# ScalarE magnitudes with a running bf16 maximum, and reordered attention, diagonals and first FFN tiles, in a layer of eight cores

### What is the reference?

```python
xn = _layernorm(x)                                 # 4096 x 1024 per core
# s: chunks of 64 tokens, real FFT along the chunk (33 frequencies)
#  - 4 lowest: block-causal attention on real and imaginary part, 16 heads, 4 KV heads
#  - 29 highest: depthwise causal conv (7 taps), gelu, 1024x1024 product, gate
#  - inverse FFT
s = _L0_attn_ref(xn, ...)
def block_quant(v, m_bits=3, bk=32):               # blocks of 32 along K share a scale
    amax = jnp.max(jnp.abs(vb), axis=-1, keepdims=True)
    e = jnp.floor(jnp.log2(jnp.maximum(amax, tiny)))
    scale = jnp.exp2(e - m_bits)
    return jnp.round(vb / scale) * scale
h = gelu(block_quant(xn) @ block_quant(w_fc).T + b_fc)      # 4096 x 4096
g = _silu(block_quant(h) @ block_quant(w_proj).T + b_proj)
x = x + s * g
```

### What does the change do?

- ACT makes `|h|` (times 1 - 2^-9) in bf16 after each gelu step, three buffers in turn (`act_ab`). DVE keeps a running maximum of these 512-wide rows in bf16 (`dve_ab`), in place of the four reductions over fp32 `h_t`. The scale of h is then worked out on bf16.
- ACT normalises x for the FFN (`act_xn`) ahead of its quantisation on DVE.
- In attention DVE does both parts of the weight quantisation before the next maximum. The diagonals are made by DVE (real part) and ACT (imaginary part), not by POOL.
- At the start, PE waits for one constant alone before the FFT, and the weights on the POOL queue wait for the fourth load of x.
- Around the first FFN tiles: `WpjT` is loaded from the POOL queue, x subtiles 2 and 3 are loaded earlier and quantised within fc of tile 0, their transposes use psB, and the rest of h of tile 0 is quantised within fc of tile 1. Subtile 0 is quantised one step later.

```diff
@@ -210,15 +216,15 @@
 
     es_f = ExitStack()
     WfcT = sb("WfcT", (128, 16 * 2048), BF16, es_f)
-    gap = sb("gap", (128, 256), F32, es_f)
     WpjT = sb("WpjT", (128, 16 * 2048), BF16, es_f)
     h_t = sb("h_t", (128, 32 * TT), F32, es_f)
     hq_t = sb("hq_t", (128, 32 * TT), BF16, es_f)
-    acc_t = sb("acc_t", (128, 512), F32, es_f)
+    ab_t = sb("ab_t", (128, 3 * 512), BF16, es_f)
+    acc_t = sb("acc_t", (128, 512), BF16, es_f)
+    rsb_t = sb("rsb_t", (128, 256), BF16, es_f)
     scb_t = sb("scb_t", (128, 256), BF16, es_f)
     am32 = sb("am32", (128, 32), F32, es_f)
-    sc32 = sb("sc32", (128, 32), F32, es_f)
-    rs32 = sb("rs32", (128, 32), I32, es_f)
+    sc32 = sb("sc32", (128, 32), BF16, es_f)
     xa_t = sb("xa_t", (128, 1024), F32, es_f)
     xi_t = sb("xi_t", (128, 1024), BF16, es_f)
     xqT_t = sb("xqT_t", (128, 8 * TT), BF16, es_f)
...
@@ -342,13 +349,13 @@
     def tok3(ap, w):
         return ap.rearrange("p (t k) -> p t k", k=w)
 
-    NCST = 11
+    NCST = 10
 
 
     def sync_program(e):
         e.dma_start(out=quarter(xt, 0), in_=x_h[0:128, :]).then_inc(x_ld[0], 16)
+        e.dma_start(out=Fp.ap(), in_=Fp_h).then_inc(fp_ld, 16)
         e.dma_start(out=quarter(xt, 1), in_=x_h[128:256, :]).then_inc(x_ld[1], 16)
-        e.dma_start(out=Fp.ap(), in_=Fp_h).then_inc(cst_ld, 16)
         e.dma_start(out=quarter(xt, 2), in_=x_h[256:384, :]).then_inc(x_ld[2], 16)
         e.dma_start(out=quarter(xt, 3), in_=x_h[384:512, :]).then_inc(x_ld[3], 16)
...
@@ -383,19 +390,15 @@
             store_wu(e, n)
         load_x(e, 0)
         load_x(e, 1)
+        load_x(e, 2)
         e.wait_ge(wq_st[0], 16 * NSEQ // 2)
         e.wait_ge(wq_st[1], 16 * NSEQ // 2)
         e.wait_ge(t_y, NSUB)
-        for b in range(4):
-            e.dma_start(out=WpjT.ap()[:, 8192 * b:8192 * b + 8192].rearrange(
-                "p (u x) -> p u x", u=4), in_=wpj_s[4 * b:4 * b + 4].rearrange(
-                "u p x -> p u x")).then_inc(wp_ld, 16)
         e.dma_start(out=bpj_t.ap(), in_=bpj_h).then_inc(cst_ld, 16)
         e.wait_ge(ss_st[0], 16 * NSUB // 2)
         e.wait_ge(ss_st[1], 16 * NSUB // 2)
+        load_x(e, 3)
         load_sx(e, 0)
-        load_x(e, 2)
-        load_x(e, 3)
         for i in range(NT):
             if i + 2 < NT:
...
@@ -462,21 +466,18 @@
         load_w(e, pwr.ap(), pwrT_h, D, pw_ld)
         e.wait_ge(t_gate, 1)
         load_w(e, pwi.ap(), pwiT_h, D, pw_ld)
-        e.wait_ge(cst_ld, 16 * NCST)
-        e.wait_ge(t_ot, 8)
-        for comp in range(2):
-            for dblk in range(8):
-                for j in range(KS):
-                    c = dblk + 8 * (j + KS * comp)
-                    last = e.tensor_scalar(dwdg_ap(comp, j, dblk), I128b.ap(),
-                                           dw_t.ap()[:, c:c + 1], None, op0=AluOpType.mult)
-                last.then_inc(p_dw, 1)
         for n in range(NSUB):
             e.wait_ge(s_s2, n + 1)
             e.dma_start(out=s_s[128 * n:128 * n + 128, :], in_=half(s_ring, n)) \
                 .then_inc(ss_st[n % 2], 16)
         e.wait_ge(ss_st[0], 16 * NSUB // 2)
         e.wait_ge(ss_st[1], 16 * NSUB // 2)
+        e.wait_ge(wq_st[0], 16 * NSEQ // 2)
+        e.wait_ge(wq_st[1], 16 * NSEQ // 2)
+        for b in range(4):
+            e.dma_start(out=WpjT.ap()[:, 8192 * b:8192 * b + 8192].rearrange(
+                "p (u x) -> p u x", u=4), in_=wpj_s[4 * b:4 * b + 4].rearrange(
+                "u p x -> p u x")).then_inc(wp_ld, 16)
 
 
...
@@ -621,7 +622,10 @@
         if n >= 2:
             e.wait_ge(s_conv, n - 1)
         if g == 0:
-            e.wait_ge(p_dw, z + 1)
+            if comp == 0:
+                e.wait_ge(v_dw, dblk + 1)
+            else:
+                e.wait_ge(s_dw, dblk + 1)
         if g >= 1 and z == 0:
             e.wait_ge(s_wev, 5 * g)
         L = NL[comp]
...
@@ -678,9 +682,10 @@
         last.then_inc(t_y, 1)
 
     def tensor_program(e):
-        e.wait_ge(cst_ld, 16 * NCST)
+        e.wait_ge(fp_ld, 16)
         for n in range(NSUB):
             pe_dft(e, n)
+        e.wait_ge(cst_ld, 16 * NCST)
         pe_qkv(e)
         pe_gate(e)
         pe_scores(e, 0)
...
@@ -734,6 +739,10 @@
                                wqs(n)[:, 128 * z:128 * z + 128], I128b.ap())
         last.then_inc(t_wtr, 1)
 
+
+    def xtr_ps(n):
+        return psB.ap() if n in (2, 3) else psA.ap()
+
     def pe_xtr(e, n):
         e.wait_ge(v_xq, n + 1)
         a = n % 2
@@ -741,8 +750,12 @@
             e.wait_ge(s_wev, 16)
         if n == 1:
             e.wait_ge(v_h, 31)
+        if n == 2:
+            e.wait_ge(v_h, 32)
+            e.wait_ge(s_s2, NSUB)
+        ps = xtr_ps(n)
         for s in range(8):
-            last = e.matmul(psA.ap()[:, 1024 * a + 128 * s:1024 * a + 128 * s + 128],
+            last = e.matmul(ps[:, 1024 * a + 128 * s:1024 * a + 128 * s + 128],
                             xi_t.ap()[:, 128 * s:128 * s + 128], I128b.ap(),
                             start=True, stop=True)
         last.then_inc(t_xtr, 1)
...
@@ -769,7 +782,7 @@
         if c == 0 and i >= 1:
             e.wait_ge(v_u, 2 * i)
         if c == 0 and i == 0:
-            e.wait_ge(s_s2, NSUB)
+            e.wait_ge(s_xev, 4)
             e.wait_ge(wp_ld, 64)
         e.wait_ge(v_hq, 4 * i + c + 1)
         wp4 = WpjT.ap().rearrange("p (c j n) -> p c j n", c=16, n=64)
@@ -784,7 +797,6 @@
 
     def pe_ffn(e):
         pe_fc(e, 0)
-        e.wait_ge(s_gelu, 16)
         pe_xtr(e, 2)
         pe_xtr(e, 3)
         for i in range(NT):
...
@@ -857,33 +870,29 @@
             dve_w(e, 3 * n + part)
 
     def dve_xq(e, n):
-        e.wait_ge(xa_ld, 16 * (n + 1))
-        e.tensor_scalar(xa_t.ap(), xa_t.ap(), mean_t.ap()[:, n:n + 1],
-                        rstd_t.ap()[:, n:n + 1], op0=AluOpType.subtract,
-                        op1=AluOpType.mult)
-        e.drain()
+        e.wait_ge(s_xn, n + 1)
         e.tensor_reduce(am32.ap(), blk3(xa_t.ap()), axis=AX.X, op=AluOpType.max,
                         apply_absolute_value=True)
         dve_scales32(e)
         if n >= 1:
             e.wait_ge(t_xtr, n)
         xi = xi_t.ap().bitcast(I16)
-        e.tensor_tensor(blk3(xi), blk3(xa_t.ap()), bc32(rs32.ap().bitcast(F32)),
+        e.tensor_tensor(blk3(xi), blk3(xa_t.ap()), bc32(am32.ap()),
                         op=AluOpType.mult).then_inc(v_xfree, 1)
         e.drain()
         e.tensor_tensor(blk3(xi_t.ap()), blk3(xi), bc32(sc32.ap()),
                         op=AluOpType.mult).then_inc(v_xq, 1)
 
-    def dve_amax(e, i, c):
-        a = acc_t.ap()
-        e.wait_ge(s_gelu, 16 * i + 4 * c + 4)
-        src = h_t.ap()[:, 2048 * c:2048 * c + 2048].rearrange("p (t k) -> p k t", k=TT)
-        e.drain()
-        e.tensor_reduce(a[:, 0:256] if c == 0 else a[:, 256:512], src, axis=AX.X,
-                        op=AluOpType.max, apply_absolute_value=True)
-        if c in (1, 2):
-            e.drain()
-            e.tensor_tensor(a[:, 0:256], a[:, 0:256], a[:, 256:512], op=AluOpType.max)
+    def abp(m):
+        return ab_t.ap()[:, 512 * (m % 3):512 * (m % 3) + 512]
+
+
+    def dve_ab(e, i, q):
+        m = 16 * i + q
+        e.wait_ge(s_ab, m + 1)
+        e.drain()
+        e.tensor_tensor(acc_t.ap(), abp(m - 1) if q == 1 else acc_t.ap(), abp(m),
+                        op=AluOpType.max).then_inc(v_ab, 1)
 
     def dve_hscales(e):
         a = acc_t.ap()
...
@@ -891,11 +900,11 @@
         e.scalar_tensor_tensor(a[:, 0:256], a[:, 0:256], TINY, a[:, 256:512],
                                op0=AluOpType.max, op1=AluOpType.max)
         e.drain()
-        e.tensor_scalar(a[:, 256:512].bitcast(I32), a[:, 0:256].bitcast(I32), EXPMASK, None,
+        e.tensor_scalar(a[:, 256:512].bitcast(I16), a[:, 0:256].bitcast(I16), 0x7F80, None,
                         op0=AluOpType.bitwise_and)
         e.drain()
         e.tensor_scalar_mul(scb_t.ap(), a[:, 256:512], 0.125)
-        e.tensor_scalar(a[:, 0:256].bitcast(I32), a[:, 256:512].bitcast(I32), -1.0, RS_K,
+        e.tensor_scalar(rsb_t.ap().bitcast(I16), a[:, 256:512].bitcast(I16), -1.0, RS_KH,
                         op0=AluOpType.mult, op1=AluOpType.add)
         e.drain()
 
...
@@ -941,20 +950,23 @@
             .then_inc(v_out, 1)
 
     def dve_ffn(e):
-        dve_xq(e, 2)
-        e.wait_ge(cst_ld, 16 * (NCST + 1))
-        e.tensor_scalar_mul(bpj_t.ap(), bpj_t.ap(), 0.5)
-        for c in range(4):
-            dve_amax(e, 0, c)
+        for q in range(1, 16):
+            dve_ab(e, 0, q)
+            if q == 2:
+                dve_xq(e, 2)
+            if q == 9:
+                dve_xq(e, 3)
+            if q == 13:
+                e.wait_ge(cst_ld, 16 * (NCST + 1))
+                e.tensor_scalar_mul(bpj_t.ap(), bpj_t.ap(), 0.5)
         dve_hscales(e)
         dve_hq(e, 0, 0)
-        dve_xq(e, 3)
-        for c in range(1, 4):
-            dve_hq(e, 0, c)
         for i in range(NT):
             for q in range(16):
-                if i + 1 < NT and q % 4 == 3:
```

(79 more changed lines are left out.)

### Where does the old version spend its time?

One profiled execution on the slowest core, in us unless ns is written; L12 is line 12 of the kernel. 1 busy time (PEld: TensorE's weight loads), 2 busy tenths in 40 slices (PEclk: granted clock), 3 DMA queues, 4 the chain that ended last, 5 costly groups with the idle time before them and its releaser, 6 DMA issues.

```text
span 1675.6 us, 23346 instructions; the slowest of 8 cores (1669.8 to 1675.6 us)
## 1 busy us (share of the span) xinstructions
PE 1350.7 (81%) x8667; PEld 847.6 (51%) x8672; DVE 1221.1 (73%) x1224; ACT 515.8 (31%) x1001; POOL 121.9 (7%) x187
## 2 busy tenths in 40 slices
PE   0338456699999847399999999999999999999964
PEld 0224233255454426267657657656756755765721
DVE  2556779176878331878888888888889889889852
ACT  2782332134343213123213313313312322321300
POOL 1120009900000000000000000000000000000000
PEclk9998558599999968699999999999999999999987
DMA  9879235054656647002122122112112112112212
GB/s 187 210 218 200 86 113 168 9 183 167 218 180 232 220 143 260 18 26 73 39 91 80 46 77 89 51 64 89 51 64 89 63 52 101 56 47 89 76 51 75
DMA packets 50159, 182.27 MB, mean 109 GB/s; under 512 B 5400, under 2 KB 7808, under 8 KB 45952
## 3 DMA queue, kind: packets, MB, share of 16 engines
q1 hardware_dynamic: 38160, 152.47, 27.5%
q0 software_dynamic: 11888, 28.31, 7.2%
HBM read 141.96 MB, written 50.33 MB: 115 GB/s over the span
## 4 chain that ended last, share of the span: by engine, by line
PE 49%; DVE 19%; DVEq 10%; DMA 7%; POOL 5%; ACT 3%; issue 3%; SPq 3%; ACTq 0%; POOLq 0%
PE psA L761 19%; PE psB L779 12%; POOL dwdg L471 5%; DVEq L864 5%; PE psA L632 4%; DVE acc_t L882 3%; PE psA L656 3%; PE psB L656 3%; DMA xa_t<-x 3%; DMA xt<-x 3%; DVE xi_t L871 2%; DVE am L865 2%; DVE hq_t L907 2%; DVE xi_t L874 2%; DVE s_t L931 1%
## 5 line engine op out<-in xcount | busy, mean ns | idle before, releaser
L779 PE MATMUL psB<-WpjT,hq_t 128*128 128x512 bf16 x2048 | 470.2, 391 | 14.7 <-DVE th_t L925 14.7
L761 PE MATMUL psA<-xqT_t,WfcT 128*128 128x256 bf16 x4096 | 454.6, 274 | 3.6 <-ACT xqT_t L1220 2.8
L761 PEld LDWEIGHTS psA<-xqT_t,WfcT 128*128 128x128 bf16 x4096 | 402.7, 98 | 56.1 <-issue 4.3
L779 PEld LDWEIGHTS psB<-WpjT,hq_t 128*128 128x128 bf16 x2048 | 204.4, 100 | 262.8 <-issue 43.0
L1230 ACT ACTIVATE h_t<-psA,bfc_t 128x256 f32<-128x256 f32 x512 | 214.5, 471 | 313.4 <-PE psA L761 304.0
L882 DVE TENSOR_REDUCE acc_t<-h_t 128x256 f32<-128x2048 f32 x64 | 235.9, 3687 | 54.4 <-ACT h_t L1230 51.6
L907 DVE TENSOR_TENSOR hq_t<-h_t,acc_t 128x2048 int16<-128x2048 f32 x64 | 146.5, 2289 | 40.7 <-PE psB L779 38.5
L1220 ACT CAST xqT_t<-psA 128x512 bf16<-128x512 f32 x64 | 34.4, 589 | 352.3 <-PE psA L745 352.3
L835 DVE TENSOR_REDUCE wam<-wst 128x64 f32<-128x2048 f32 x32 | 94.5, 2952 | 0.5 <-issue 0.5
L471 POOL TENSOR_SCALAR dwdg<-I128b_sb,dw_t 128x128 bf16<-128x128 bf16 x112 | 80.7, 759 | 99.0 <-PE psB L591 99.0
L911 DVE TENSOR_TENSOR hq_t<-hq_t,scb_t 128x2048 bf16<-128x2048 int16 x64 | 78.4, 1225 | 6.2 <-issue 0.4
(11 more groups left out here) (131 smaller groups left out, 1373.9 us busy)
## 6 DMA issues: line engine op xcount, KB each, us to landing
xt<-x SPq DMA_DIRECT2D x32, 512.0 KB, 4.3
wst<-wpjP SPq DMA_DIRECT2D x16, 1024.0 KB, 5.6
wst<-wfcP SPq DMA_DIRECT2D x16, 1024.0 KB, 5.7
s_s<-s_ring POOLq DMA_DIRECT2D x32, 512.0 KB, 3.6
xa_t<-x SPq DMA_DIRECT2D x32, 512.0 KB, 3.6
s_t<-s_s SPq DMA_DIRECT2D x32, 512.0 KB, 4.6
x_t<-x SPq DMA_DIRECT2D x32, 512.0 KB, 5.6
out<-s_t SPq DMA_DIRECT2D x32, 512.0 KB, 2.6
```

The lines of the kernel that those rows point to most:

```text
L761: last = e.matmul(psA.ap()[:, 512 * (q % 4) + TT * r: 512 * (q % 4) + TT * r + TT], WfcT.ap()[:, 1024 * t + 128 * s:1024 * t + 128 * s + 128],
L779: last = e.matmul(bankB(2 * a + nh), hq_t.ap()[:, TT * t + 128 * a:TT * t + 128 * a + 128], wp4[:, 8 * nh:8 * nh + 8, t, :], start=(t == 0 ...
```

### How long did it take before?

| what | value |
|---|---|
| time, median of 3 executions | 1679.96 us (1678.6 to 1717.7) |
| time of the profiled execution | 1676.96 us |
| its span, slowest core | 1675.6 us (cores: 1669.8 to 1675.6) |
| PE busy | 1350.7 us, 81% |
| DVE busy | 1221.1 us, 73% |
| ACT busy | 515.8 us, 31% |
| POOL busy | 121.9 us, 7% |
| L761, matmuls of fc (16 tiles) | 454.6 us busy |
| L779, matmuls of the projection (16 tiles) | 470.2 us busy |
| L745, transposes of quantised x | 22.0 us busy |
| L882, DVE maximum over h_t, x64 | 235.9 us busy, 3687 ns each |
| L1230, ACT gelu, x512 | 214.5 us busy |
| L1220, ACT copy of 128x512, x64 | 34.4 us busy, 589 ns each |
| L861, DVE normalises x, x32 | 25.8 us busy, 807 ns each |

### What happened to the run time?

Change in run time: -8.0%.

The changed kernel took 1546.08 us (median of 4 executions) against 1679.57 us for the kernel before (4 executions): ratio 0.9203, 95% interval 0.9182 to 0.9224, so 133 us or 8% less. One execution of each kernel was slow (1717.7 and 1580.1 us; in the latter the four cores of one die showed a granted clock of 0.91 to 0.92 and not 0.94), and the ratios here leave such slow executions out. The profiled execution took 1546.99 us; its slowest core spans 1545.3 us.

The account below looks back on a forecast made before the run. PE was taken to set the FFN's pace, held up by late DVE. Gains of 50 (tiles), 25 (first tiles), 32 (diagonals), 10 (attention), 5 (start) and 5 us (later x) sum to 127: 1680 to 1553 us, 8 in 10 within 1525 to 1598.

Parts of the forecast that it names:

- The FFN tiles: FFN: PE runs without a break at about 57.5 us per tile, saving 3.6 us over 14 tiles, 50 us.
- What made DVE early: FFN: four reductions of 3687 ns and two normalisations of 807 ns delay x; about 16 us per tile leaves DVE.
- Later x quantisation in group 3 gives 5 us: Convolution group 3: quantising x later saves 5 us.
- The first tiles: First FFN tiles, before fc of tile 1: nearly all of a single 25.9 us wait goes, 25 us.
- The diagonals: Before the convolution: POOL's 80.7 us on the path, split over two faster engines, costs some 10 us; gain counted 32 us.
- Attention: Attention: PE waits 39.8 us for normalised output; the new order frees perhaps 10 us.
- The start: Start of kernel: PE's 34.9 us wait mostly hides loads that go on, so the gain is 5 us.
- The strongest way to the other side: FFN: ACT's magnitudes stretch fc to 66 us tiles, 15 lose 75 us, total 1678 us; within 2% given 0.05.

### Why was the prediction right in its sum, and wrong in two of its steps?

The prediction was 1553 us within 1525 to 1598; measured were 1546.08 us. The main cause of the gain is that PE, which sets the pace of the FFN, no longer runs dry once in every tile: 58.6 of the 130.3 us of the profiled spans lie in the stretch of 14 FFN tiles, in which PE's wait for quantised x went from 36.3 to 0.2 us. The second cause is that POOL's 80.7 us of diagonals left the path: 34 us of the time came back when they alone were made by POOL again. That the sum, 127 us, came within 4 us of the gain of the spans is partly luck. Three terms (tiles, diagonals, first tiles) were too small by 15.9 us together; against them stood two that were too large by 10.3 us (start, later quantisation of x) and 3.7 us that were lost in stretches it left out.

**The FFN tiles: expected 50 us, measured 58.6.** The prediction took DVE's lateness for the cause, and PE at about 57.5 us per tile once it was gone; PE alone needs 56.5. It measured the slow quarter of the projection, 8.0 us, against a quarter of the mean projection, 7.35 us, a mean that already includes the long quarters; at full rate it is 6.9. 36 us of the gain are the wait itself. The rest, 22 us, is mostly the granted clock: behind twelve of the thirteen waits of 2.7 to 3.3 us it averaged 0.81 to 0.87 over a quarter of the projection, which then took 8.0 to 8.6 us and not 6.9, together 18.6 us. A run shows it: in the kernel before with 12 extra matmuls in the gap these quarters ran at full rate, its 14 tiles took 18.8 us less, and the whole 1664.1 us against 1681.0.

**What made DVE early: the step that failed.** The prediction credited "four reductions of 3687 ns and two normalisations of 807 ns" together. They do not add. With the normalisation back on DVE a tile stays at 56.5 us: the new maximum alone brings nearly the whole gain of the tiles (all but 1.5 us of waits in 14 of them). With only the old fp32 maximum back on DVE a tile takes 57.9 us, so the normalisation alone goes two thirds of the way from the mean of 60.7 us ((880.5 - 30.5) / 14, with fc of tile 1 taken off) to 56.5: it halves the wait, from 36.3 to 17.3 us over 13 tiles, and behind the shorter wait the quarter runs at full rate again. Either one takes the clock's cost away and a good part of the same wait, and the second finds little left. Nor did all four reductions stand ahead of that x: DVE waited for the gelus of ACT before the first and the third of a tile, and only the last two, 7.4 us, lie on the chain to it. In one tile of the timeline of DVE before:

```profile
888.12 3.67 DVE L882 TENSOR_REDUCE acc_t<-h_t 128x256 f32<-128x2048 f32 x1 [2.14 <-ACT h_t L1230]
...
897.13 3.73 DVE L882 TENSOR_REDUCE acc_t<-h_t 128x256 f32<-128x2048 f32 x1
...
902.09 3.67 DVE L882 TENSOR_REDUCE acc_t<-h_t 128x256 f32<-128x2048 f32 x1 [0.72 <-ACT h_t L1230]
...
911.59 3.69 DVE L882 TENSOR_REDUCE acc_t<-h_t 128x256 f32<-128x2048 f32 x1
```

Moving the normalisation to ACT was even a loss: the changed kernel without it took 1536.8 us, 9 us less than with it.

**"Later x quantisation in group 3 gives 5 us": wrong for this kernel.** The stretch from the last convolution to fc of tile 0 grew from 76.8 to 79.2 us. The later place itself was worth what was forecast, or nearly: with DVE normalising in it the stretch took 72.9 us, 3.9 less than before. ACT's part in it then cost 6.3 us, which the prediction had at nothing. ACT normalises in its program order, and there it waited 18.9 us for the load of x with the copy behind it for which PE then waited 17.2 us. The wait for the load was not removed; it was moved from DVE, behind which PE had waited 21.8 us for a product of DVE, to ACT, which had copies of PE's results behind it.

**The first tiles: expected 25 us, measured 28.1.** Right in size, though the reorder is not the only cause. With only the old order around these tiles put back fc of tile 1 starts 13.6 us later; about as much came without the order, most of it (8.7 us of the longest wait) with the shorter maxima. And even in the new order ACT's wait of 6.5 us for the fourth subtile stopped PE for 3.2 us within fc. With DVE normalising, the whole way from the last convolution to fc of tile 1 took 110.9 us, not 122.4.

**The diagonals: expected 32 us, measured 36.2** in their stretch, and 34 us in the whole time when they alone went back to POOL. The two faster engines take 249 ns (DVE) and 390 ns (ACT) for one, POOL 615 ns at the median, and they work side by side.

**Attention: expected 10 us, measured 9.8**, and 9 us when the old order alone was put back. **The start: expected 5 us, measured 2.1**: the first FFT no longer waited 34.9 us for constants, but the waits for normalised x grew by 33 us (from 56.3 to 89.4), since the loads of x set that stage's pace both times. This stage had no run of its own.

**The strongest way to the other side** was that magnitudes in ACT's order stretch fc. In the 14 tiles they did not: fc took 27.95 us before and after, and the magnitude of 634 ns fits beside 840 ns of gelus into a step of 1.75 us. The Trainium skill, ScalarE: Activation LUTs, section "What ACT_TABLE_LOAD costs", gives an ACTIVATE as 186 ns plus 0.833 ns per element, with about 93 ns more for each pointer operand; an estimate from it is 613 ns for 512 elements, and 1225 ns for 1024 elements with two pointers, and the measured 634 and 1239 ns agree. The mechanism was real only at the first tiles, where ACT also waited for DVE (4.5 us) and for loads. With the magnitudes taken out and the fp32 maximum back on DVE, fc of tile 1 began 8.9 us earlier.

### What carries over to other kernels?

When one wait ends a loop's period, price the idle gap together with what the clock costs behind it, and do not add the gains of two changes that shorten the same chain: the first may take the whole wait, and the second then pays only its own costs. Before work moves to an engine with idle time, look at what it must wait for and at what stands behind it in that engine's order; an engine that was 31% busy before the move can still hold up the kernel if it stops for a load. A wait that is filled with work of no use can be a quick test of whether a gap or its neighbour is what costs.

### What did the runs show of the hardware?

- Useless matmuls made the kernel faster: 12 of them (2.75 us) per tile took 17 us off, as the granted clock stayed at 1.00 over the quarter behind them.
- How long a wait is does not settle alone what the clock does behind it. Over the eight cores of one profile, none of the 104 waits of 1.24 to 1.65 us per tile had a slow quarter behind it (the changed kernel with the fp32 maximum put back), and 81 of the 104 waits of 2.64 to 3.27 us had one (the kernel before); behind the other 23 it took 7.07 us, as behind no wait. Ahead of the convolution of groups 1 to 3 PE waits 2.1 us in both kernels (2.35 us ahead of group 3 after the change), and the 28 matmuls behind it take 5.30 us at a granted clock of 1.00 or up to 6.97 us at 0.76. In the kernel before 7 of the 24 such places (8 cores) were slow, after the change 12. On the slowest core of each profile, from which the times of the stretches are read, it was none before and two after, 3.2 us together, and that makes up the 2.9 us that these groups seem to have lost. It differs from core to core, so it is not shown to be an effect of the change.
- The running maximum of 512 bf16 elements takes DVE 425 ns, 15 per tile 6.4 us, against 14.7 us for four reductions over the same data in fp32. The Trainium skill, VectorE: DVE Perf Modes, section "What auto-detection actually checks", says that an instruction whose tensors are all 16-bit with unit step may run at twice the rate; the trace's 1225 ns for 2048 16-bit elements beside 2288 ns with an fp32 operand agrees. Being 16-bit is not enough: the second multiply of x, whose scale was fp32 before and is bf16 now, with one value for 32 elements, took 1225 ns for 1024 elements both times.
